# The short convolution of a state-space layer applied after its projection instead of inside it

### What does this kernel compute?

```python
x = x + L0_attn(layernorm(x)); x = x + L0_ffn(layernorm(x))
x = x + L1_attn(layernorm(x)); x = x + L1_ffn(layernorm(x))

def L0_attn(x, W_in, dw_weight, dw_bias, W_bc, W_out, skip, A_log, dt_bias):   # DI = 256, K = 4, H = N = 32
    proj = einsum('btd,od->bto', x, W_in)
    gate, value_raw = proj[..., :DI], proj[..., DI:2 * DI]
    params = proj[..., 2 * DI:].reshape(B, T, H, 2)
    xp = pad(value_raw, ((0, 0), (K - 1, 0), (0, 0)))
    conv = dw_bias + sum(xp[:, k:k + T, :] * dw_weight[:, k] for k in range(K))
    value = silu(conv)
    dt = clip(softplus(params[..., 0] + dt_bias), DT_MIN, DT_MAX)
    kd = K_MAX * sigmoid(params[..., 1])
    bc = einsum('bti,oi->bto', value, W_bc).reshape(B, T, H, 4, N)   # then each vector of 32 is normalised
    # a recurrence over t with a 2x2 transition for each (head, n), inputs from bc and value, then
    return einsum('bti,oi->bto', (y + skip * value) * silu(gate), W_out)
```

### What was edited?

The convolution runs behind the projection. TensorE makes one product for each half of the channels, without taps. ScalarE multiplies it by the last tap, and VectorE adds the other three, each over shifted columns, reading the product from PSUM. The silu reads the sum from SBUF. The taps are loaded by channel (4 KB) and no longer broadcast to all partitions (512 KB). On SyncE's queue only x, `w_in` and, from `w_bc` on, the loads of before are left; the small loads are issued by ScalarE. TensorE's warm-up grows from 9 to 12 products. The padding of `xp` and its memset go.

```diff
+FIRST_WARM = 12
...
-    xn, dwb, wk, pick = cut(TILES, D), cut(DI, KC), cut(KC, DI), cut(LINKS, 2, P)
+    xn, conv, other, pick = cut(TILES, D), cut(2, T), cut(2 * T), cut(LINKS, 2, P)
...
-    xp = cut(T + PAD)
+    xp = cut(T)
...
         sp.dma_start(w_in[:], ins["w_in"]).then_inc(s["w_loaded"], 16)
-        sp.dma_start(alog[0:H, :], ins["A_log"]).then_inc(s["alog_loaded"], 16)
-        for t in range(TILES):
-            sp.dma_start(A[t * H:(t + 1) * H], ins["A_log"]).then_inc(s["A_loaded"], 16)
-        sp.dma_start(db[:], ins["db"]).then_inc(s["conv_loaded"], 16)
...
-        def tap_weights(tap):
-            dve.tensor_tensor(wk[:, tap], w_in[:, DI + PCOL:], dwb[:, :, tap], ALU.mult).then_inc(s["wk"], 1)
+        def add_tap(c, tap):
+
+            back = KC - 1 - tap
+            dve.wait_ge(s["tap"], 4 * c + back)
+            dve.scalar_tensor_tensor(out=conv[:, c, back:], in0=CONV[c][:, 0:T - back], scalar=dw[:, c, tap:tap + 1],
+                                     in1=conv[:, c, back:], op0=ALU.mult, op1=ALU.add).then_inc(s["tap"], 1)
 
         dve.wait_ge(s["dtb_loaded"], 16)
         dve.wait_ge(s["dk_ready"], 1)
         raw = DK[:, 0:TILES * PCOL].rearrange("p (t c) -> p t c", c=PCOL)[:, :, 0:H]
         dve.tensor_tensor(dt[:].rearrange("p (t h) -> p t h", h=H), raw,
                           dtb[:].unsqueeze(1).broadcast_to([P, TILES, H]), ALU.add).then_inc(s["biased"], 1)
-        dve.wait_ge(s["w_loaded"], 16)
-        dve.wait_ge(s["conv_loaded"], 32)
-        tap_weights(0)
         dve.wait_ge(s["exp2"], 2)
         dve.tensor_scalar(e2[:], e2[:], BIG, None, ALU.min).then_inc(s["capped"], 1)
-        tap_weights(1)
+        add_tap(0, 2)
         dve.wait_ge(s["ln2"], 2)
         dve.tensor_scalar(dt[:], e2[:, 0], DT_MIN, DT_MAX, ALU.max, ALU.min).then_inc(s["dt"], 1)
         dve.wait_ge(s["dt"], 1)
         dve.wait_ge(s["kd"], 1)
         dve.scalar_tensor_tensor(out=fm[:], in0=kd[:], scalar=K_MAX, in1=dt[:], op0=ALU.mult,
                                  op1=ALU.mult).then_inc(s["fm"], 1)
-        for tap in range(2, KC):
-            tap_weights(tap)
+        add_tap(0, 1)
+        add_tap(0, 0)
         dve.memset(low(-1)[:, 0], 0.0).then_inc(s["init"], 1)
         dve.memset(low(-1)[:, 1], 1.0).then_inc(s["init"], 1)
         for n in range(2):
             dve.wait_ge(s["exF"], n + 1)
             dve.tensor_tensor(ab[:, n], dt[:], ex[:, n], ALU.mult).then_inc(s["ab"], 1)
+        for tap in (2, 1, 0):
+            add_tap(1, tap)
         dve.reciprocal(rdt[:], dt[:]).then_inc(s["rdt"], 1)
...
-        def convolve(c, taps):
-            for tap in taps:
-                pe.wait_ge(s["wk"], tap + 1)
-                mm = pe.matmul(CONV[c][:], wk[:, tap, c * P:(c + 1) * P], xp[:, tap:tap + T], start=(tap == 0),
-                               stop=(tap == KC - 1))
-            if tap == KC - 1:
-                mm.then_inc(s["conv"], 1)
+        def project_value(c):
+            pe.matmul(CONV[c][:], w_in[:, DI + PCOL + c * P:DI + PCOL + (c + 1) * P], xp[:]).then_inc(s["raw"], 1)
 
         def project_gate(c):
-            pe.matmul(GATE[c][:], w_in[:, c * P:(c + 1) * P], xp[:, PAD:]).then_inc(s["gate_ready"], 1)
+            pe.matmul(GATE[c][:], w_in[:, c * P:(c + 1) * P], xp[:]).then_inc(s["gate_ready"], 1)
 
         pe.wait_ge(s["consts"], 3)
 
-        for _ in range(WARM):
+        for _ in range(FIRST_WARM):
             pe.matmul(GATE[1][:, 0:P], k.ident[:], k.ident[:])
         for t in range(TILES):
             pe.wait_ge(s["xn"], t + 1)
...
         pe.wait_ge(s["w_loaded"], 16)
         pe.wait_ge(s["xnT_taken"], 1)
         for t in range(TILES):
-            mm = pe.matmul(DK[:, t * PCOL:(t + 1) * PCOL], xp[:, PAD + t * P:PAD + (t + 1) * P], w_in[:, DI:DI + PCOL])
+            mm = pe.matmul(DK[:, t * PCOL:(t + 1) * PCOL], xp[:, t * P:(t + 1) * P], w_in[:, DI:DI + PCOL])
         mm.then_inc(s["dk_ready"], 1)
         for c in range(2):
+            project_value(c)
+        for c in range(2):
             project_gate(c)
-        convolve(0, range(KC - 2))
 
         pe.wait_ge(s["lf"], 1)
         pe.matmul(CUM[:, 0:P], ones_lt[:], lf[:]).then_inc(s["LF"], 1)
         pe.matmul(CUM[:, P:2 * P], ones_le[:], lf[:]).then_inc(s["LF"], 1)
-        convolve(0, range(KC - 2, KC - 1))
         for n in range(3):
             if n < 2:
                 pe.wait_ge(s["ab"], n + 1)
...
                 pe.wait_ge(s["exF"], 3)
                 pe.wait_ge(s["abT_taken"], 1)
             pe.transpose(ABT[n][:, 0:P], ab[:, n] if n < 2 else ex[:, 2], k.ident[:]).then_inc(s["abT_ready"], 1)
-        convolve(0, range(KC - 1, KC))
-        convolve(1, range(KC))
...
         act.dma_start(dtb[:], ins["dt_bias"].rearrange("(a h) -> a h", a=1).broadcast_to([P, H])).then_inc(s["dtb_loaded"], 16)
-        act.dma_start(dwb[:], ins["dw"].unsqueeze(0).broadcast_to([P, DI, KC])).then_inc(s["conv_loaded"], 16)
+        act.dma_start(alog[0:H, :], ins["A_log"]).then_inc(s["alog_loaded"], 16)
+        act.dma_start(dw[:], ins["dw"].rearrange("(c p) k -> p c k", p=P)).then_inc(s["conv_loaded"], 16)
+        act.dma_start(db[:], ins["db"]).then_inc(s["conv_loaded"], 16)
+        for t in range(TILES):
+            act.dma_start(A[t * H:(t + 1) * H], ins["A_log"]).then_inc(s["A_loaded"], 16)
         act.preload_act_table_set("natural_log_exp_and_others")
...
         act.activation(e2[:, 0], dt[:], ACT.Exp).then_inc(s["exp2"], 1)
+        act.wait_ge(s["conv_loaded"], 32)
+        act.wait_ge(s["raw"], 1)
+        act.mul(conv[:, 0], CONV[0][:], dw[:, 0, KC - 1:KC]).then_inc(s["tap"], 1)
         act.wait_ge(s["capped"], 1)
         act.activation(e2[:, 1], e2[:, 1], ACT.Ln, bias=1.0).then_inc(s["ln2"], 1)
         act.activation(e2[:, 0], e2[:, 0], ACT.Ln, bias=1.0).then_inc(s["ln2"], 1)
...
         act.activation(kd[:], e2[:, 1], ACT.Exp, scale=-1.0).then_inc(s["kd"], 1)
         act.wait_ge(s["fm"], 1)
         act.activation(lf[:], fm[:], ACT.Ln, bias=1.0).then_inc(s["lf"], 1)
+        act.wait_ge(s["raw"], 2)
+        act.wait_ge(s["tap"], 4)
+        act.mul(conv[:, 1], CONV[1][:], dw[:, 1, KC - 1:KC]).then_inc(s["tap"], 1)
         act.wait_ge(s["LF"], 2)
         act.activation(ex[:, 0], CUM[:, 0:P], ACT.Exp).then_inc(s["exF"], 1)
         act.activation(ex[:, 1], CUM[:, P:2 * P], ACT.Exp, scale=-1.0).then_inc(s["exF"], 1)
...
         act.wait_ge(s["abT_ready"], 3)
         act.copy(feL[:], ABT[2][:, P - 1:P]).then_inc(s["abT_taken"], 1)
         act.preload_act_table_set("silu_and_others")
-        act.wait_ge(s["conv_loaded"], 32)
         for c in range(2):
-            act.wait_ge(s["conv"], c + 1)
-            act.activation(m["valueT"][:, c], CONV[c][:], ACT.Silu, bias=db[:, c:c + 1]).then_inc(s["value"], 1)
+            act.wait_ge(s["tap"], 4 * (c + 1))
+            act.activation(m["valueT"][:, c], conv[:, c], ACT.Silu, bias=db[:, c:c + 1]).then_inc(s["value"], 1)
```

More of the change, by code:

```diff
@@ L153, in front @@
 def front(k, m, ins, scratch, sb, sem, block):
-    PAD = KC - 1
     PCOL = 2 * H
@@ L165, in front @@
     db = sb("db", P, 2)
+    dw = sb("dw", P, 2, KC)
     skip = sb("skip", P, 2)
@@ L193, in front @@
     alphaA = m["bc"][:, HG * LINKS:].rearrange("p u (t n) -> p (u t) n", n=N)
-    sq = (dwb.rearrange("p o t -> p (o t)"), wk.rearrange("p t o -> p (t o)"))
+    sq = (conv.rearrange("p c t -> p (c t)"), other)
     half = xn.rearrange("p t (a n) -> p (t a) n", n=N // 2)
@@ L200, in front @@
         "mv", "vare", "std", "rstd", "xn", "xnT_ready", "xnT_taken", "dk_ready", "biased", "exp2", "capped", "ln2",
-        "dt", "kd", "fm", "lf", "LF", "exF", "ab", "abT_ready", "abT_taken", "aexp", "wk", "pf", "pfT_ready",
-        "pfT_taken", "em", "AB", "rdt", "init", "id_stored", "rec", "conv", "value", "gate_ready", "gate", "uT_ready",
+        "dt", "kd", "fm", "lf", "LF", "exF", "ab", "abT_ready", "abT_taken", "aexp", "raw", "tap", "pf", "pfT_ready",
+        "pfT_taken", "em", "AB", "rdt", "init", "id_stored", "rec", "value", "gate_ready", "gate", "uT_ready",
         "u", "g_ready", "lng", "LG", "D", "last_stored", "de_loaded", "de", "phi", "factors", "ent_ready", "ent",
@@ L491, in _ @@
         act.activation(rstd[:], std[:], ACT.Exp, scale=-0.5).then_inc(s["rstd"], 1)
-        act.wait_ge(s["consts"], 4)
         act.wait_ge(s["xnT_ready"], TILES)
-        act.copy(xp[:, PAD:], XT[:]).then_inc(s["xnT_taken"], 1)
+        act.copy(xp[:], XT[:]).then_inc(s["xnT_taken"], 1)
         act.wait_ge(s["alog_loaded"], 16)
@@ L575, in _ @@
                            pattern=[[1, P]], channel_multiplier=-1).then_inc(s["consts"], 1)
-        pool.memset(xp[:, 0:PAD], 0.0).then_inc(s["consts"], 1)
         pool.wait_ge(s["aexp"], 2)
-        pool.wait_ge(s["consts"], 4)
+        pool.wait_ge(s["consts"], 3)
         pool.tensor_tensor(emask[:], k.ident[0:PCOL, 0:H], k.ident[0:PCOL, H:PCOL], ALU.add).then_inc(s["em"], 1)
```

### What did one profiled run look like?

One profiled execution on the slowest core, in us unless ns is written; L12 is line 12 of the kernel. 1 busy time (PEld: TensorE's weight loads), 2 busy tenths in 40 slices (PEclk: granted clock), 3 DMA queues, 4 the chain that ended last, 5 costly groups with the idle time before them and its releaser, 6 DMA issues.

```text
span 324.8 us, 5619 instructions; the slowest of 8 cores (316.2 to 324.8 us)
## 1 busy us (share of the span) xinstructions
PE 285.7 (88%) x1855; PEld 183.0 (56%) x1855; DVE 210.7 (65%) x672; ACT 174.8 (54%) x349; POOL 153.0 (47%) x218
## 2 busy tenths in 40 slices
PE   5499999999999676858696999999998999999994
PEld 4344334344444454545464668889643565577883
DVE  0359999999879379799999043201558877864200
ACT  1137667669745864654453554623666666553421
POOL 1229487878947748669897630000005344351000
PEclk9679999999999989899999899999999999999999
DMA  3890333414569734448986004800000000000000
GB/s 107 223 336 13 129 132 151 171 69 166 226 187 271 221 99 125 147 119 240 302 244 234 0 2 92 293 0 2 1 0 0 2 0 2 0 4 0 2 0 16
DMA packets 27247, 35.16 MB, mean 108 GB/s; under 512 B 2385, under 2 KB 22353, under 8 KB 25681
## 3 DMA queue, kind: packets, MB, share of 16 engines
q1 hardware_dynamic: 26930, 34.26, 33.2%
q10 hardware_dynamic: 288, 0.54, 0.4%
HBM read 26.20 MB, written 8.60 MB: 107 GB/s over the span
## 4 chain that ended last, share of the span: by engine, by line
PE 59%; POOL 13%; issue 10%; DVE 7%; DMA 6%; ACT 3%; SPq 0%; POOLq 0%; DVEq 0%; ACTq 0%
PE banks L1232 13%; PE banks L239 12%; POOL det L1061 4%; PE banks L1434 4%; PE banks L1206 3%; PE banks L1418 3%; DMA x<-in_x 3%; POOL wide L1062 2%; PE banks L401 2%; PE banks L457 2%; DMA ring<-psi 2%; PE banks L465 2%; POOL early L1062 2%; PE banks L1408 2%; POOL early L1042 2%
## 5 line engine op out<-in xcount | busy, mean ns | idle before, releaser
L239 PE MATMUL banks<-wide,valueT 128*128 128x512 f32 x128 | 58.4, 599 | 0.2 <-ACT u L535 0.2
L1717 POOL TENSOR_SCALAR pr<-pr,rs,sg 128x512 f32<-128x512 f32 (+1 forms) x32 | 20.9, 663 | 72.3 <-DVE rs L1625 72.3
L239 PEld LDWEIGHTS banks<-wide,valueT 128*128 128x128 f32 x128 | 23.7, 190 | 33.2 <-issue 32.1
L951 DVE TENSOR_TENSOR det<-banks,ring 128x1024 f32<-128x1024 f32 x32 | 37.9, 1214 | 2.2 <-DMA ring<-psi 2.2
L380 DVE SCALAR_TENSOR_TENSOR banks<-ring,beta,banks 128x64 f32<-128x64 f32 x128 | 35.6, 278 | 0.0
L617 POOL TENSOR_TENSOR spare<-spare 128x512 f32<-128x512 f32 (+3 forms) x40 | 27.5, 688 | 13.6 <-ACT spare L264 11.2
L1061 POOL TENSOR_TENSOR det<-det 128x256 f32<-128x256 f32 x32 | 23.4, 732 | 19.9 <-DVE det L951 19.9
L833 ACT COPY early<-banks 128x512 f32<-128x512 f32 x32 | 18.9, 591 | 24.2 <-PE banks L714 24.2
L377 DVE TENSOR_TENSOR banks<-banks,bc 128x64 f32<-128x64 f32 x128 | 29.1, 227 | 2.0 <-DVE ring L383 0.8
L711 PE MATMUL banks<-ident,det 128*128 128x128 f32 x64 | 14.0, 302 | 18.6 <-POOL det L1061 7.7
L1232 PE MATMUL banks<-bc 128*128 128x256 f32 x128 | 28.6, 380 | 0.0
(11 more groups left out here) (225 smaller groups left out, 578.6 us busy)
## 6 DMA issues: line engine op xcount, KB each, us to landing
ring<-psi SPq DMA_DIRECT2D x15, 768.0 KB, 8.1
psi<-ring SPq DMA_DIRECT2D x7, 1024.0 KB, 3.9
wide<-in_w_bc SPq DMA_DIRECT2D x4, 1024.0 KB, 11.2
bc<-in_f_h SPq DMA_DIRECT2D x2, 1024.0 KB, 10.5
wide<-in_f_h SPq DMA_DIRECT2D x2, 1024.0 KB, 7.3
bc<-in_wkv SPq DMA_DIRECT2D x1, 1024.0 KB, 10.2
ring<-psi SPq DMA_DIRECT2D x2, 384.0 KB, 6.8
bc<-in_f_w SPq DMA_DIRECT2D x3, 256.0 KB, 6.5
```

What stands on the lines that cost most here:

```text
L239: mm = pe.matmul(k.bank[4 + g % 2 * 2 + u][:], m["valueT"][:, c, t * P:(t + 1) * P], w_bc[:, c, o:o + 4 * HN], start=(c == 0), stop=(c == 1))
L951: dve.tensor_tensor(pp[:, q % 2].rearrange("p (i b k c n) -> p i b k c n", b=2, k=2, c=2, n=N), sc.unsqueeze(4).broadcast_to([P, G4, 2, 2, ...
L1717: pool.tensor_scalar(row, row, rs[:, g % 2, sl, h:h + 1], sg[:, sl, hd:hd + 1], ALU.mult, ALU.mult).then_inc(s["scaled"], 1)
```

### How long did it take before?

| | |
|---|---|
| median of 3 runs | 323.27 us (322.4 to 323.56) |
| the profiled execution | 326.47 us, span of its slowest core 324.8 us |
| spans of the eight cores | 316.2 to 324.8 us, granted clock 0.968 to 0.992 |
| busy, share of the span | TensorE 88%, VectorE 65%, ScalarE 54%, GpSimd 47% |
| chain that ended last | TensorE 59%, GpSimd 13%, issue 10%, VectorE 7%, DMA 6%, ScalarE 3% |

### Faster or slower?

The kernel now needs 2.5% more time.

The kernel became slower: 331.24 us in the median of 4 runs (330.77 to 331.43) against 322.98 us, a ratio of 1.0248 (95% interval 1.0225 to 1.0272). The forecast was 320.9 us and faster. The profiled execution took 331.3 us.

A forecast was written before the change was run, and what follows sets the result against it. VectorE's recurrence was taken to gate the mixing stage. Terms gave -3.4 us at the high clock and -0.6 at the low, weighted 65 to 35 about -2.4 us on 323.27: 320.9 us, range 318.6 to 323.2.

The forecast's parts named there:

- x lands 2 to 4 us earlier, taken as 2.6: Loads at the start: without the 512 KB broadcast of the taps, x lands 2 to 4 us earlier; 2.6 taken.
- A stall of ScalarE's eight issues would leave 1 us of that: Ahead of ScalarE's first table load: eight issues could stall like SyncE's 5.57 us, leaving about 1 us of x's gain.
- The clock stays high in the small projections, for 1.0 us: TensorE's small projections: longer warm-up and earlier x nearly close its pause; at a high clock 1.94 us halve, saving 1.0 us.
- The chain from the small projections to the recurrence gets 0.2 us longer at the high clock or 2.0 at the low: Between small projections and recurrence: 8.4 us become 8.6 at the high clock or 10.4 at the low, losing 0.2 or 2.0.
- A saving counts if it brings the recurrence's start forward, and TensorE's part is absorbed: At the join near 85 us: VectorE's recurrence gates the mixing stage, so savings for TensorE alone should mostly be absorbed.
- The strongest way to slower: ScalarE's issues leave 1 us of earlier x, clock stays low, taps' 2.0 us win: 324.3 us; 0.06 for over 0.5% slower.

### Why was the prediction wrong?

**Main cause, which the prediction didn't have.** In the kernel before, the four 4 KB copies of `A_log` were issued ahead of the 4 MB of `w_bc`, on the same queue. The change put them on ScalarE's queue, and SyncE then issued `w_bc` at 2.29 us. In the kernel before, its slowest core had issued `w_bc` from 8.98 us on. The copies landed while `w_bc` was coming in. On the slowest core ScalarE stood idle for 8.03 us, until 19.31, in front of the exponential of `A`, and behind it in its list stood the exponentials of the step's chain, whose input was ready. With the small loads put back on SyncE's queue alone, the kernel took 1.0067 times the time before instead of 1.0248. With only `w_bc` held back until they had landed, it took 1.0044. With only the exponential moved behind that chain, 1.0115. And the kernel before with nothing but the loads moved took 1.0219. So of the 2.5% lost, about 1.8 to 2.0 points come from the loads: some 1.3 from ScalarE's wait, and the rest goes with x arriving later. The step of the prediction that failed is this one: it took 2.6 us off for an earlier x and put nothing down for the moved loads beyond the time of their issue. Measured over the eight cores, x came 0.5 us later and the recurrence started 6.6 us later.

The Trainium skill, page "DMA: Bandwidth & Descriptors", section "Issuing engines are not separate DMA queues", says that transfers issued by different engines "will ultimately run on the same 16 DMA engines and interleave with each other". The traces agree: on the same queue of ScalarE, the copies took 10.0 us to land with `w_bc` under way and 4.3 us without it.

**x lands 2 to 4 us earlier, taken as 2.6.** Missed. In the mean of the cores x came at 8.23 us instead of 7.72. The landing time of 8.3 us that the step started from was the longest of the eight cores, which range from 4.4 us. Removing the 512 KB broadcast does help, by 1.3 us (x at 6.43), but only when `w_bc` isn't issued early; in the changed kernel the early `w_bc` took more than that back. The prediction read SyncE's 5.57 us of issues ahead of `w_bc` only as a stall. They also held 4 MB back: on that core `w_bc` was issued from 8.98 us on, and x was in at 9.16.

**A stall of ScalarE's eight issues would leave 1 us of that.** The place was right, the mechanism wrong. The issues did end late (7.23 us on the slowest core, table load until 8.54), but that cost 0.3 us there (8.24 to 8.55 us, ahead of ScalarE's first step on x); the time went by the landing of what had been issued.

**The clock stays high in the small projections, for 1.0 us.** Mostly missed, and blind to what followed. The small projections took 1.29 us instead of 1.94 on the slowest core, but still 1.94 on six of the eight; from x to VectorE's step on them the mean fell by 0.25 us. The eight products of the convolution had kept TensorE at work right up to the `w_bc` projection. Without them it pauses, and in all kernels with the new convolution where TensorE got no other work instead, the clock was 0.50 to 0.68 in the mean of 24 to 32 us, core by core, where before it was 1.00 on every core. That is the second cause. With products that nobody reads put into those pauses, on top of the loads put back, the clock was 1.00 on all cores, the way from the first `w_bc` product to the product of the recurrence's last state fell from 57.7 to 56.1 us, and the ratio went from 1.0067 to 1.0003. The 1.6 us are clear on the traces; the intervals of the two ratios overlap a little. The Trainium skill, page "TensorE: Matmul & The Clock Gate", section "What's actually happening", puts it so: "the default state is throttled, and activity releases the throttle." The runs agree: 0.50 to 0.68 without the extra products, 1.00 with them.

**The chain from the small projections to the recurrence gets 0.2 us longer at the high clock or 2.0 at the low.** Too small, and it cost less than its size. The three taps of the second half were put at 2.0 us, and from the first exponential of the cumulative sums to the recurrence 3.80 us pass instead of 1.92. But with the loads put back, the whole chain, from VectorE's step on the small projections to the recurrence, took 9.6 us instead of 7.2 in the mean of the cores, 2.4 us more. The prediction's own terms don't give its sums either: 8.4 us, less 2.6 of TensorE at the high clock, plus 0.6 of ScalarE and 2.0 of taps is 8.4 and not 8.6; at the low clock it is 11.0 and not 10.4. With the three taps left out (and the loads back), the recurrence started 1.52 us earlier and the state was ready only 0.39 us earlier; the ratio moved from 1.0067 to 1.0053, less than its uncertainty.

**A saving counts if it brings the recurrence's start forward, and TensorE's part is absorbed.** The runs showed it the other way round. ScalarE copies the recurrence's states out between its copies of what TensorE's `w_bc` projection gives, and VectorE can't run more than a block or two ahead of these copies. So that projection sets the end: the clock alone moved that end by 1.6 us with the recurrence's start unchanged (22.06 and 22.10 us), and VectorE's waits for these copies fell from 1.96 to 0.33 us. This is also why the two looked tied at 85 us before: there, too, VectorE waited for such a copy, for 0.7 to 0.8 us on every core. The recurrence's start matters by another link: in the changed kernel ScalarE waits for the recurrence's first eight steps before it copies `u`, the transposed values that TensorE's first `w_bc` product stands behind, and on all cores that product comes 5.7 us behind the recurrence's start. A late recurrence therefore makes a late projection. Where it started early, the product didn't follow it: the distance was 7.3 us in the kernel before and 7.1 with the three taps left out.

The strongest way to slower was given as 324.3 us. It held the low clock and the taps and no load but x, and so was 7 us short. Between the kernel with the exponential moved and the one with the loads put back lies 0.5 point, with overlapping intervals. The traces put it at the start: x came 1.9 us later, VectorE's step on the small projections 2.2 us and the recurrence 2.25 us. No run moved x alone. With both causes gone (the loads back and TensorE filled) the new convolution made no difference that could be measured: 1.0003 (0.9968 to 1.0038).

### What carries over to other kernels?

A transfer moved to an idle queue is not moved out of the way: ask which bulk load now starts earlier than before, which small load it meets, and what stands behind that load's wait in its engine's list. Work taken off TensorE may have been what held its clock for the next stage, so look at the granted clock of the stretch behind the work, too. Where two chains seem tied at a join, find the instruction whose wait ends last, and its place in that engine's list, before choosing one of them.

### What did the runs show of the hardware?

Four loads of 4 KB (32 rows of 128 bytes each) took 10.0 us to land, in the median, while 4 MB were coming in on the other queue, and 4.3 us on the same queue without that; over the cores it was 8.7 to 11.3 us and 2.3 to 4.6 us. With the small loads back, TensorE worked 1.22 us of the four from 20 to 24 us and paused for 2.44 us among them; then its clock stood at 0.50 (1.2 GHz), still so from 28 to 32 us with TensorE busy for 3.99 us of 4 (core 2).
